# Writing the token numbers into the routing row one pipeline pass later, in the router step instead of the residual step

## The chip, the core and the metric

The kernel runs on one core of a Trainium2 chip. The metric is the device time in microseconds from start to end of one execution. The core has five engines that matter here, each with its own instruction queue that is worked off strictly in order: PE (TensorE, matrix products and transposes), DVE (VectorE), ACT (ScalarE), POOL (GpSimd, which also issues the indirect DMAs) and SP (SyncE, which only issues DMAs). Engines wait for each other and for DMAs through semaphores; a wait holds back everything queued behind it on that engine.

## What is computed

A transformer block on 8 sequences of 256 tokens with 256 features: layer norm, attention with 16 heads and one shared key and value head, residual sum, a second layer norm, a router, and a mixture of 64 experts of which each token uses 8.

```
x   = x + attention(layernorm(x)) @ w_proj.T + b_proj
h   = layernorm(x)
p   = softmax(h @ router.T)            # 64 experts
top_v, top_i = top_k(p, 8)
for each expert e:
    y    = (silu(gate_e(h)) * up_e(h)) @ down_e.T
    out += comb[:, e] * y               # comb = top_v where e was chosen
x   = x + out
```

## The kernel before

**Two phases.** In phase 1 each of the 8 blocks (one sequence, 256 tokens, two tiles of 128) goes through attention and router, and ends as 256 *routing rows*. A routing row has 256 normalised features, the token's number (column ID) and 64 expert probabilities (columns PR), 321 values in all. Each row is scattered by indirect DMA to 8 places in the DRAM buffer `rows`, one region per expert: 8 scatters per tile, 16 per block, 128 in all, issued by POOL in `send` (L504). In phase 2 the tiles of each expert are read back (`xt<-rows`), go through the expert's matrices, and the products are added to the output by indirect DMA with the token number read from column ID as index (L523).

**The software pipeline of phase 1.** `run_phase1` is a list of steps written out by hand; every engine runs through the same list and does its own part of each step. The loop variable p is called a pass here. In pass p the scores and softmax of block p are computed, the projection and residual sum of block p-1, the router of block p-2, and the scatters of block p-3 (its last six of eight parts; the first two parts of block p-2 follow at the end of the pass). The blocks after attention use two buffers by parity: `row_sb[:, b % 2]` holds the routing rows of block b until its 16 scatters have been read out, and is then filled again for block b+2. Each scatter adds 16 to the semaphore `sent[b % 2][tile]` when it has landed.

**The steps that matter**, in the order of one pass p:

- ACT `x_norm(p+1)` and `row_norm(p-2)` (L578): the normalised features are written into `xn` and into `row_sb`. `row_norm` waits until the scatters of block p-4, which used the same half of `row_sb`, have landed.
- DVE `rotate(p+1, 0)` (L719, L724: `rot_a`, `rot_b`), for which POOL `rotary_sum(p+1, 0)` waits (L487).
- POOL `send(p-3, 2)` to `send(p-3, 5)`, two scatters each, in between.
- DVE `top(p-2)` (L786, `neg_top`), then `normal`, `choose` (L793 to L806), `slots` (L811 to L819); the last instruction of `slots`, L819 `slot_ix`, lets POOL start the scatters of that block.
- POOL `rotary_sum(p+1, 1)`, `bias(p)` (L494), `send(p-3, 6)`.
- DVE `add_up(p-1)`: L734 writes the residual sum x2, then the DVE waits for the scatters of block p-3, writes the token number into `row_sb` (L738), and adds 256 to the counter `token` (L740).
- SP `store(p-1)` and `clear(p)`: a store of x2 and 8 zero fills of 321 KB, released by L734.
- POOL `send(p-3, 7)`: the last two scatters of block p-3 stand in the list behind `add_up(p-1)`. POOL does not wait for the DVE here.
- DVE `keep_even(p, 3)` (L700, `pT`), `row_moments` (L744), four `peak` steps (L692, `neg_max`), `root` (L759 to L779, ending in `shift`, for which ACT waits in `x_norm` and `row_norm`). PE's `scores(p, 5)` (L919) waits for the L700 of `keep_even(p, 3)`.
- POOL `send(p-2, 0)` and `send(p-2, 1)`.

`dve.drain()` makes the DVE finish what it has begun, since a following instruction reads what an earlier one wrote.

Of the kernel before, what the change touches and what calls it, by code (L numbers as in the profile page):

```python
# [10 lines left out]
I32 = mybir.dt.int32  # L11
# [3 lines left out]
B, S, D = 8, 256, 256  # L15
T = B * S
NT = S // P
# [4 lines left out]
E, TOPK, F = 64, 8, 128  # L22
# [16 lines left out]
ID, PR = D, D + 1  # L39
# [29 lines left out]
def wait(eng, sem, value):  # L69

    if isinstance(value, int) and value <= 0:
        return
    eng.wait_ge(sem, value)


def moe_block(nc, x, wqkv, wproj, bproj, wrouter, wexpert, cos_t, sin_t, consts, out, rows, acc1, acc2):
    acc = (out, acc1, acc2)
    with ExitStack() as ctx:
        def sb(name, shape, dt=F32):
            return ctx.enter_context(nc.sbuf_tensor(name, shape, dt))  # L80

        def sem(name):
            return ctx.enter_context(nc.semaphore(name))
# [46 lines left out]
        token = sb("token", [P, NT])  # L130
        row_sb = sb("row_sb", [P, 2, NT, ROW])
# [63 lines left out]
        sent = [[sem(f"sent{p}{t}") for t in range(NT)] for p in range(2)]  # L195
# [16 lines left out]
        def nothing(*_):  # L212
            pass
# [462 lines left out]
        def _(dve):  # L676
            v = nc.vector
# [50 lines left out]
            def add_up(b):  # L728
                dve.wait_ge(proj_ready, b + 1)
                dve.wait_ge(xb_ready, b + 1)  # L730

                wait(dve, x2_stored[b % 2], b // 2 * 16)
                wait(dve, xn2_ready, b - 1)
                v.tensor_tensor(x2[:, b % 2, :, :], psM[0][:].rearrange("p (t n) -> p t n", t=NT), xb[:, b % 2, :, :],  # L734
                                ALU.add).then_inc(x2_ready, 1)
                for t in range(NT):
                    wait(dve, sent[b % 2][t], b // 2 * TOPK * 16)
                v.tensor_copy(row_sb[:, b % 2, :, ID].bitcast(I32), token[:])  # L738
                dve.drain()
                v.tensor_scalar(token[:], token[:], float(S), None, ALU.add)  # L740

            def moments(source, c0):
                for t in range(NT):
# [38 lines left out]
            def top(b):  # L782
                dve.wait_ge(logits_ready, b + 1)

                wait(dve, exp_ready, b)
                v.reduce_max(neg_top[:], psM[0][:, 0:NT * E].rearrange("p (t e) -> p t e", t=NT), AX.X,  # L786
                             negate=True).then_inc(top_ready, 1)

            def choose(b, part):
                pr = row_sb[:, b % 2, :, PR:PR + E]  # L790
                if part == 0:
                    dve.wait_ge(exp_ready, b + 1)
                    v.reciprocal(esum[:], esum[:])  # L793
                    dve.drain()
                    v.tensor_tensor(pr, eprob[:], esum[:].unsqueeze(2).to_broadcast([P, NT, E]), ALU.mult)
                    dve.drain()
                    for t in range(NT):
                        v.max(top8[:, t, :], pr[:, t, :])
                if part == 1:
                    dve.drain()  # L800
                    for t in range(NT):
                        v.match_replace(marked[:, t, :], top8[:, t, :], pr[:, t, :], -1.0)
                    dve.drain()

                    wait(dve, rank_ready, b)
                    v.tensor_scalar(chosen[:], marked[:], 0.0, None, ALU.is_lt).then_inc(chosen_ready, 1)  # L806
# [17 lines left out]
            for part in range(3):  # L824
                root(-3, part)
            run_phase1(peak=peak, keep_even=keep_even, normal=normal, rotate=rotate, add_up=add_up, row_moments=row_moments,
                       x_moments=x_moments, root=root, top=top, choose=choose, slots=slots)


# [352 lines left out]
```

## Time and profile before

| | us |
|---|---|
| runs | 679.4, 686.52, 684.71 (median 684.71) |
| profiled execution, own time | 683.73 |
| its span in the trace | 681.5 |
| first and last scatter of phase 1 begin | 86.12 and 321.86 |
| busy: PE 505.0, DVE 289.1, ACT 278.2, POOL 394.9 | of 681.5 |

The profiled execution's own time is 2.2 us longer than its span. Phase 1 takes the first 324 us, up to the landing of the last scatter; the rest is phase 2. An engine's busy share says little by itself: in phase 1 all four engines work in a ring, and the question is which wait holds the ring up once per pass.

### The profile page before, as it was taken

To read this page: it belongs to the slowest core of one execution; us is meant where nothing else is said; L and a number is where in the kernel's file an instruction comes from. 1 tells how busy PE (TensorE), PEld (TensorE's weight loads), DVE (VectorE), ACT (ScalarE), POOL (GpSimd) and SP (SyncE) were. 2 spreads that over 40 slices of the span, in tenths; PEclk is the share of its full clock that TensorE was granted. 3 is DMA by queue.
4 is the path that set the end of the run, shared out by engine and by line. 5 is a ranking of instruction groups with operands and counts; after the bars stand their busy time and mean duration, and the time that the engine had idled before them with its cause. 6 is when DMAs were issued, how large, how long until landed. Compare 5 with 4: busy or idle time off the path is not lost.

```text
span 681.5 us, 12711 instructions
## 1 busy us (share of the span) xinstructions
PE 505.0 (74%) x3181; PEld 359.9 (53%) x3181; DVE 289.1 (42%) x910; ACT 278.2 (41%) x695; POOL 394.9 (58%) x336
## 2 busy tenths in 40 slices
PE   6899997795949488625798879797979878577700
PEld 3455654362616255312686767676757656456500
DVE  3577886684847477540132223222223222223300
ACT  2687885573737365210243334333334332122200
POOL 1201238264553764777187888878788878654630
PEclk9999999796969799956899989999999998797855
DMA  8914294729181755873599999999999999998767
GB/s 285 332 31 146 57 252 150 217 73 269 59 257 65 221 179 177 251 273 134 159 191 244 269 242 269 249 263 247 268 259 252 275 220 246 234 237 220 168 108 162
DMA packets 93373, 139.84 MB, mean 205 GB/s; under 512 B 9488, under 2 KB 77328, under 8 KB 92816
## 3 DMA queue, kind: packets, MB, share of 16 engines
q1 hardware_dynamic: 62416, 88.11, 41.8%
q0 software_dynamic: 28752, 45.30, 33.1%
q10 hardware_dynamic: 2160, 5.90, 2.6%
q8 instruction: 19, 0.31, 0.2%
q14 instruction: 26, 0.21, 0.1%
HBM read 70.07 MB, written 73.40 MB: 211 GB/s over the span
## 4 chain that ended last, share of the span: by engine, by line
DMA 29%; PE 21%; issue 18%; POOL 17%; DVE 7%; DVEq 2%; ACT 2%; SPq 1%; POOLq 1%; ACTq 0%
DMA acc<-y,xt 14%; POOL rows L504 7%; POOL acc L523 6%; DMA xt<-rows 6%; PE psS L919 5%; PE psS L1105 4%; DMA rows<-row_sb,slot_ix 4%; DMA out_dram<-y,xt 3%; PE psS L923 2%; DMA out_dram<-acc 2%; PE psS L937 2%; POOL out_dram L523 2%; PE psO L963 1%; PE psM L996 1%; PE psM L1096 1%
## 5 line engine op out<-in xcount | busy, mean ns | idle before, releaser
L523 POOL DMA_INDIRECT acc<-y,xt x114 | 176.9, 1552 | 62.1 <-issue 28.8
L1105 PE MATMUL psS<-xtT,w_sb 128*128 128x256 f32 (+1 forms) x712 | 156.1, 365 | 0.9 <-issue 0.4
L504 POOL DMA_INDIRECT rows<-row_sb,slot_ix x128 | 123.5, 965 | 54.6 <-issue 43.3
L1105 PEld LDWEIGHTS psS<-xtT,w_sb 128*128 128x128 f32 x712 | 123.0, 201 | 15.1 <-issue 3.8
L875 DVE TENSOR_TENSOR hid<-gate,psS 128x256 f32<-128x256 f32 (+1 forms) x89 | 34.1, 384 | 184.0 <-ACT gate L663 178.7
L558 ACT ACTIVATE probs<-psS,neg_max 128x128 f32<-128x128 f32 (+1 forms) x256 | 85.2, 441 | 54.5 <-DVE neg_max L692 54.2
L1096 PE MATMUL psM<-consts_sb,xt 128*128 128x128 f32 x306 | 53.5, 293 | 59.3 <-DMA xt<-rows 58.9
L919 PE MATMUL psS<-kbd,qT 64*128 64x512 f32 x192 | 58.0, 681 | 46.7 <-DVE pT L700 44.0
L648 ACT COPY xtT<-psM 128x512 f32<-128x512 f32 (+1 forms) x89 | 46.7, 526 | 107.6 <-PE psM L1096 106.5
L1096 PEld LDWEIGHTS psM<-consts_sb,xt 128*128 128x128 f32 x306 | 35.3, 146 | 86.9 <-DMA xt<-rows 60.3
L487 POOL TENSOR_TENSOR qk<-rot_a,rot_b 128x272 f32<-128x272 f32 x16 | 12.5, 778 | 113.7 <-DVE rot_b L724 113.6
L523 POOL DMA_INDIRECT out_dram<-y,xt x39 | 60.6, 1554 | 29.2 <-DVE y L881 17.8
L663 ACT ACTIVATE gate<-psS 128x256 f32<-128x256 f32 (+1 forms) x89 | 31.4, 353 | 104.1 <-PE psS L1105 94.3
L692 DVE TENSOR_REDUCE neg_max<-psS 128x2 f32<-128x512 f32 (+1 forms) x96 | 61.4, 682 | 14.9 <-PE psS L923 14.6
L1116 PE MATMUL psS<-w_sb,hid 128*128 128x256 f32 x178 | 56.1, 398 | 0.4 <-DVE hid L875 0.2
L937 PE MATMUL psS<-consts_sb,probs 128*128 128x128 f32 x384 | 49.4, 274 | 0.1
L937 PEld LDWEIGHTS psS<-consts_sb,probs 128*128 128x128 f32 x384 | 43.5, 141 | 5.4 <-issue 1.8
L919 PEld LDWEIGHTS psS<-kbd,qT 64*128 64x128 f32 x192 | 15.5, 195 | 58.2 <-DVE pT L700 45.6
L881 DVE TENSOR_SCALAR y<-psS,pcol 128x256 f32<-128x256 f32 x89 | 43.0, 483 | 3.8 <-PE psO L1116 1.4
L869 DVE COPY pcol<-xt 128x2 f32 (+2 forms) x89 | 16.3, 184 | 66.5 <-DMA xt<-rows 56.6
L896 PE MATMUL psS<-mask_bf,ones_bf 128*128 128x512 bf16 x103 | 27.0, 423 | 19.0 <-DMA rows<-row_sb,slot_ix 11.1
L567 ACT COPY pT<-psS 128x512 f32<-128x512 f32 x48 | 29.0, 609 | 22.5 <-PE psS L937 22.4
(130 smaller groups left out, 603.4 us busy)
## 6 DMA issues: line engine op xcount, KB each, us to landing
w_sb<-wexpert SPq DMA_DIRECT2D x74, 384.0 KB, 5.3
rows<-zeros SPq DMA_DIRECT2D x64, 321.0 KB, 6.6
xt<-rows SPq DMA_DIRECT2D x64, 321.0 KB, 4.5
w_sb<-wexpert ACTq DMA_DIRECT2D x15, 384.0 KB, 5.6
acc<-zeros SPq DMA_DIRECT2D x18, 256.0 KB, 5.7
out_dram<-acc POOLq DMA_DIRECT2D x4, 1024.0 KB, 9.8
xt<-rows SPq DMA_DIRECT2D x25, 160.5 KB, 4.0
x_sb<-x SPq DMA_DIRECT2D x8, 256.0 KB, 3.9
```

The source lines that it names most:

```text
L504: nc.gpsimd.indirect_dma_start(rows, bass.IndirectOffsetOnAxis(ap=slot_ix[:, par, t, k:k + 1], axis=0), row_sb[:, par, t, :], None).then_i ...
L523: nc.gpsimd.indirect_dma_start(acc[ACC_OF[j]], bass.IndirectOffsetOnAxis(ap=xt[:, j, a, ID:ID + 1].bitcast(U32), axis=0), y[:, j, a, :], N ...
L558: last = nc.scalar.activation(probs[:, u % 4, k * nk:(k + 1) * nk], psS[u % 4][:, k * nk:(k + 1) * nk], ACT.Exp, bias=neg_max[:, u % 4, k: ...
L648: nc.scalar.copy(xtT[:, j % 2, :, 0:nsub * P], psX[j % 2][:].rearrange("p (c n) -> p c n", c=2)[:, :, 0:nsub * P]).then_inc(xtT_ready, 1)
L692: v.reduce_max(neg_max[:, u % 4, 0:nh], psS[u % 4][:].rearrange("p (h k) -> p h k", h=nh), AX.X, negate=True).then_inc(max_ready, 1)
L875: v.tensor_tensor(hid[:, j % 2, 0:nsub * P], gate[:, j % 2, 0:nsub * P], psG[j % 2][:, SLOTS:SLOTS + nsub * P], ALU.mult).then_inc(hid_rea ...
L881: v.tensor_scalar(y[:, j, 0, :], psY[0][j % 2][:, 0:D], pcol[:, j, 0:1], None, ALU.mult).then_inc(y_dve, 1)
L919: mm(psS[u % 4][:].rearrange("p (h k) -> p h k", h=nh), qT[r, b % 2, c, t * P:(t + 1) * P], kbd[r, b % 2, 2 * pair:2 * pair + nh, 0:nk], s ...
L937: last = tp(psS[u % 4][:, to * P:(to + 1) * P], probs[:, u % 4, k * P:(k + 1) * P], ident)
L1096: last = tp(psX[j % 2][:, c * S + a * P:c * S + (a + 1) * P], xt[:, j, a, c * P:(c + 1) * P], ident)
L1105: last = mm(psG[j % 2][:, gu * SLOTS:gu * SLOTS + nsub * P], w_sb[:, j, c * 2 * F + gu * F:c * 2 * F + (gu + 1) * F], xtT[:, j % 2, c, 0:n ...
L1116: last = mm(psY[a][j % 2][:, 0:D], hid[:, j % 2, a * P:(a + 1) * P], w_sb[:, j, 4 * F:4 * F + D], start=True, stop=True)
```

## The change

The wait for the scatters, the write of the token number and the increment of the counter leave `add_up` and come behind the `reduce_max` in `top`. `top(b)` runs one pass after `add_up(b)`. A drain stays behind the residual sum, since `row_moments` reads it; the drain between the write and the increment moves along. So there is one drain more per block. The functions `moments` to `top` are unchanged otherwise; the diff is cut there.

```
             def add_up(b):
...
                 v.tensor_tensor(x2[:, b % 2, :, :], psM[0][:].rearrange("p (t n) -> p t n", t=NT), xb[:, b % 2, :, :],
                                 ALU.add).then_inc(x2_ready, 1)
-                for t in range(NT):
-                    wait(dve, sent[b % 2][t], b // 2 * TOPK * 16)
-                v.tensor_copy(row_sb[:, b % 2, :, ID].bitcast(I32), token[:])
                 dve.drain()
-                v.tensor_scalar(token[:], token[:], float(S), None, ALU.add)
...
             def top(b):
                 dve.wait_ge(logits_ready, b + 1)
                 wait(dve, exp_ready, b)
                 v.reduce_max(neg_top[:], psM[0][:, 0:NT * E].rearrange("p (t e) -> p t e", t=NT), AX.X,
                              negate=True).then_inc(top_ready, 1)
+                for t in range(NT):
+                    wait(dve, sent[b % 2][t], b // 2 * TOPK * 16)
+                v.tensor_copy(row_sb[:, b % 2, :, ID].bitcast(I32), token[:])
+                dve.drain()
+                v.tensor_scalar(token[:], token[:], float(S), None, ALU.add)
```

The DVE's queue at the residual step of block 3, in pass 4, before (drains are not listed; `sent10` and `sent11` are the semaphores of the two tiles of the odd blocks, here with the value that the scatters of block 1 reach):

```order
L819 CAST slot_ix<-slot 128x16
L700 COPY pT<-psS 128x512 [waits pv_done,pT_in]
L734 TENSOR_TENSOR x<-psM,xb 128x512 [waits x2_stored1,xn2_ready,xb_ready,proj_ready]
L738 CAST row_sb<-token 128x2 [waits sent11,sent10]
L740 TENSOR_SCALAR token<-token 128x2
L700 COPY pT<-psS 128x512 [waits pv_done,pT_in]
L744 BN_STATS stats<-x 128x6 x2
L692 TENSOR_REDUCE neg_max<-psS 128x2 [waits probs_ready,scores_ready] x4
```

and the same place now:

```order
L821 CAST slot_ix<-slot 128x16
L700 COPY pT<-psS 128x512 [waits pv_done,pT_in]
L734 TENSOR_TENSOR x<-psM,xb 128x512 [waits x2_stored1,xn2_ready,xb_ready,proj_ready]
L700 COPY pT<-psS 128x512 [waits pv_done,pT_in]
L740 BN_STATS stats<-x 128x6 x2
L692 TENSOR_REDUCE neg_max<-psS 128x2 [waits probs_ready,scores_ready] x4
```

The wait on `sent` no longer stands between the residual sum and the copy for which PE waits.

The router step of the same block 3, in pass 5, now:

```order
L782 TENSOR_REDUCE neg_top<-psM 128x2 [waits exp_ready,logits_ready]
L787 CAST row_sb<-token 128x2 [waits sent11,sent10]
L789 TENSOR_SCALAR token<-token 128x2
L707 RECIPROCAL rden<-psM 128x16 [waits attnT_in,back_in]
L709 TENSOR_TENSOR attn<-psM,rden 128x256
L700 COPY pT<-psS 128x512 [waits pv_done,pT_in]
L795 RECIPROCAL esum<-esum 128x2 [waits exp_ready]
```

The two instructions and the wait, with the same values as before, stand between `neg_top` and the attention's normalising. The queues of PE, ACT and POOL are the same as before, row for row.

## Rows read from the trace of the kernel before

**Rows 1.** Waits of the DVE: waiting instruction, releaser: total, times, longest.

```profile
DVE row_sb L738 <- DMA rows<-row_sb,slot_ix: 33.6, 5, 8.4
```

**Rows 2.** DVE in time order, pass 2: start, duration, instruction, [idle before].

```profile
85.63 0.68 DVE L734 TENSOR_TENSOR x<-psM,xb 128x512 f32<-128x512 f32 x1
86.23 0.16 DVE L738 CAST row_sb<-token 128x2 int32<-128x2 f32 x1
86.46 0.17 DVE L740 TENSOR_SCALAR token<-token 128x2 f32<-128x2 f32 x1
86.57 0.69 DVE L700 COPY pT<-psS 128x512 f32<-128x512 f32 x1
...
94.85 0.16 DVE L779 SCALAR_TENSOR_TENSOR shift<-mv,rstd 128x4 f32<-128x4 f32 x1
...
100.67 0.44 DVE L719 TENSOR_TENSOR rot_a<-psM,cos_sb 128x272 f32<-128x272 f32 x1 [0.85 <-issue]
```

**Rows 3.** DVE in time order, passes 3 to 6.

```profile
114.04 0.68 DVE L734 TENSOR_TENSOR x<-psM,xb 128x512 f32<-128x512 f32 x1
...
122.76 0.17 DVE L738 CAST row_sb<-token 128x2 int32<-128x2 f32 x1 [8.04 <-DMA rows<-row_sb,slot_ix]
...
138.09 0.44 DVE L719 TENSOR_TENSOR rot_a<-psM,cos_sb 128x272 f32<-128x272 f32 x1 [0.85 <-issue]
...
151.46 0.68 DVE L734 TENSOR_TENSOR x<-psM,xb 128x512 f32<-128x512 f32 x1
...
175.41 0.44 DVE L719 TENSOR_TENSOR rot_a<-psM,cos_sb 128x272 f32<-128x272 f32 x1 [0.85 <-issue]
...
188.78 0.68 DVE L734 TENSOR_TENSOR x<-psM,xb 128x512 f32<-128x512 f32 x1
...
213.14 0.44 DVE L719 TENSOR_TENSOR rot_a<-psM,cos_sb 128x272 f32<-128x272 f32 x1 [1.51 <-PE psM L996]
...
226.51 0.68 DVE L734 TENSOR_TENSOR x<-psM,xb 128x512 f32<-128x512 f32 x1
...
244.83 1.95 DVE L779 SCALAR_TENSOR_TENSOR shift<-mv,rstd 128x4 f32<-128x4 f32 x1
```

**Rows 4.** DVE in time order, pass 8.

```profile
284.17 0.17 DVE L738 CAST row_sb<-token 128x2 int32<-128x2 f32 x1 [1.39 <-DMA rows<-row_sb,slot_ix]
```

**Rows 5.** The chain that ended last: start, duration, what; pass 5.

```profile
191.59 6.13 DMA rows<-row_sb,slot_ix
```

**Rows 6.** PE in time order, pass 4.

```profile
151.60 1.13 PE L919 MATMUL psS<-kbd,qT 64*128 64x512 f32 x4 [1.40 <-DVE pT L700]
...
161.19 2.08 PE L919 MATMUL psS<-kbd,qT 64*128 64x512 f32 x4 [8.13 <-DVE pT L700]
```

**Rows 7.** Stretch, length, busy PE, PEld, DVE, ACT, POOL (count), PEclk, DMA share, GB/s.

```profile
85.60:100.60 15.00, 13.68 (x131) 8.08 (x130) 12.23 (x38) 12.27 (x32) 6.02 (x6) 1.00 0.93 255
151.40:175.40 24.00, 15.35 (x127) 8.67 (x128) 12.57 (x38) 11.06 (x29) 8.68 (x10) 0.79 0.68 201
```

**Rows 8.** ACT in time order, pass 2.

```profile
96.05 1.08 ACT L578 ACTIVATE row_sb<-x,shift,rstd 128x256 f32<-128x256 f32 x2
```

**Rows 9.** The scatters, line 504: durations, and time to landing.

```profile
L504 POOL DMA_INDIRECT rows<-row_sb,slot_ix x128: 955/960/1187, 86.1 to 321.9; - x128
...
DMA to landing us min/median/max: 2.5/3.4/9.0
```

**Rows 10.** POOL in time order, passes 5 and 7 to 10.

```profile
176.45 0.76 POOL L487 TENSOR_TENSOR qk<-rot_a,rot_b 128x272 f32<-128x272 f32 x1 [13.63 <-DVE rot_b L724]
...
250.74 0.96 POOL L504 DMA_INDIRECT rows<-row_sb,slot_ix  x1 [0.30 <-issue]
...
261.74 0.96 POOL L504 DMA_INDIRECT rows<-row_sb,slot_ix  x1 [10.05 <-DVE slot_ix L819]
...
299.02 0.96 POOL L504 DMA_INDIRECT rows<-row_sb,slot_ix  x1 [0.30 <-DVE slot_ix L819]
...
321.86 0.96 POOL L504 DMA_INDIRECT rows<-row_sb,slot_ix  x1 [0.30 <-issue]
```

More of the change, by code:

```diff
@@ L735, in add_up @@
                                 ALU.add).then_inc(x2_ready, 1)
-                for t in range(NT):
-                    wait(dve, sent[b % 2][t], b // 2 * TOPK * 16)
-                v.tensor_copy(row_sb[:, b % 2, :, ID].bitcast(I32), token[:])
                 dve.drain()
-                v.tensor_scalar(token[:], token[:], float(S), None, ALU.add)
             def moments(source, c0):
@@ L787, in top @@
                              negate=True).then_inc(top_ready, 1)
+                for t in range(NT):
+                    wait(dve, sent[b % 2][t], b // 2 * TOPK * 16)
+                v.tensor_copy(row_sb[:, b % 2, :, ID].bitcast(I32), token[:])
+                dve.drain()
+                v.tensor_scalar(token[:], token[:], float(S), None, ALU.add)
             def choose(b, part):
```

## The prediction

> **What bounds the kernel now.** I read the list of waits first, then the DVE in order of time around the longest of them, then the same stretch on PE, POOL and ACT. The DVE stands 33.6 us in all before line 738, the write of the token number, in 5 pieces of up to 8.4, for scatters that have not landed [rows 1]. In pass 3 the residual sum L734 begins at 114.04 and the write follows at 122.76 after 8.04 us of nothing [rows 3]; the piece in pass 8 is 1.39 [rows 4]. That leaves 33.6 - 1.39 = 32.2 for the four others, in passes 3, 4, 5 and 6.
>
> The reason lies in the list of steps: the last two scatters of block p-3 stand behind `add_up(p-1)` in POOL's order, and the DVE waits inside `add_up(p-1)` for them to land. In pass 5 the last of them is issued at 191.59 and lands 6.13 later, at 197.72 [rows 5], 8.94 after that pass's L734 at 188.78 [rows 3]. The chain that ended last runs through this landing, so the stall is on the path. What waits behind the DVE shows it too: PE waits 8.13 us for the copy L700 behind the stall, and its four matmuls L919 then take 2.08 us instead of 1.13 [rows 6]. The granted clock over that stretch is 0.79, against 1.00 in pass 2, where the DVE waits for no scatter since none is outstanding [rows 7]. Pass 2 is therefore the model of a pass without the stall: it already has the attention, the router of block 0, six scatters and the zero fills.
>
> **The change, part by part.**
>
> *The wait leaves `add_up`.* I compare the same stretch, from the start of L734 to the start of the next `rot_a` L719, at which POOL and the next pass hang. In pass 2 it is 100.67 - 85.63 = 15.04 [rows 2]. In passes 3, 4 and 5 it is 24.05, 23.95 and 24.36 [rows 3], so 9.01 + 8.91 + 9.32 = 27.2 too long. Pass 6 has no `rotate`; from L734 to L779 `shift` it takes 244.83 - 226.51 = 18.32 [rows 3], against 9.22 in pass 2 [rows 2], so 9.1 too long. Together 36.3. This is more than the 32.2 of bare idle time because the slow matmuls behind the stall go with it. The bounds: 32.2, if only the idle time goes, and 36.3; I take 36.3, since pass 2 shows the whole stretch.
>
> *The piece in pass 8* (1.39) is worth nothing: POOL's first scatter of block 7 begins at 299.02 with the 0.30 that lies between any two scatters [rows 10], so POOL is still busy with block 6 when the DVE is done.
>
> *The pair of instructions moves.* It takes 86.57 - 86.23 = 0.34 from its first start to the start of what follows [rows 2]. In `top` it adds these 0.34 ahead of `normal`, `choose` and `slots`, on an engine that has little idle time there.
>
> *One drain more per block.* Without a drain L738 starts 0.08 before L734 ends (85.63 + 0.68 = 86.31 against 86.23); with one, L740 starts 0.07 after L738 ends (86.39 against 86.46) [rows 2]. So a drain costs 0.15. `add_up` loses the pair but keeps a drain: L700 would start at 86.31 + 0.07 = 86.38 instead of 86.57, which gives back 0.19 of the 0.34. Net +0.15 per pass; the passes 2 to 7 lie on the path to the first scatter of block 5: 6 x 0.15 = 0.9. Bounds: nothing, and 6 x 0.34 = 2.0.
>
> *The wait in its new place* costs nothing: `top(b)` waits for the scatters of block b-2, and ACT's `row_norm(b)`, ahead of it in the same pass, waits for the same ones. Behind `top` the writing of the probabilities is covered too. `neg_top` has signalled ACT before the wait.
>
> *What is late next.* First POOL. It idles 13.63 before `rotary_sum` in pass 5 [rows 10]; 9.0 less leaves 4.6, so it keeps up with the shorter passes. From the end of pass 6 it scatters without pause up to 250.74, and then waits 10.05 for `slot_ix` of block 5 [rows 10]. That run starts 27.2 earlier less 5 drains, 26.5, and ends at 250.74 + 0.96 + 0.30 - 26.5 = 225.5. The DVE would let the first scatter of block 5 start at 261.74 - 36.3 + 0.9 = 226.3. The DVE still comes last, by 0.8. From there to the last scatter at 321.86 POOL has 48 scatters to issue, and the whole row moves by 35.4. Phase 2 starts on their landing and does the same work as before.
>
> **Sum.** 683.73 (own time of the profiled execution) - 36.3 + 0.9 = 648.3. The profiled execution is 1.0 below the median 684.71 of the runs, so against the median it would be 649.3. If something of the gain is still missed, it is on the side of POOL: the 1.95 that L779 takes in pass 6, against 0.16 in pass 2 [rows 2, 3], stands outside my stretches and would go only if its neighbour on POOL moves; POOL's floor allows 0.8 of it. I say 648.
>
> **A rule against it.** While the DVE stands, POOL issues its scatters alone; afterwards the DVE works beside it. All 128 scatters take 955 to 1187 ns on POOL, with a median of 960 [rows 9], and the six of pass 2 lie beside a DVE that is busy 12.23 of 15.00 us [rows 7]. So a working DVE does not slow them down here, and I add nothing. The Trainium skill, "SBUF — State Buffer", section "SBUF: two separate sides", says the opposite of some DVE instructions: while one runs in a two-port mode, as an fp32 copy within SBUF does, GpSimd cannot write the descriptors of its DMAs. By its figures (some 620 ns alone, some 3100 beside such a copy) a scatter could take 2.5 us more; as an estimate from that page, ten of them in a pass would be 25 us, 11 over POOL's slack, and the time some 45 us above the old one in four passes instead of 36 below it. No row here shows it. As a mechanism of this kernel, priced from rows, it is the second rival.
>
> **Rivals.**
>
> *The wait comes back on ACT (12%).* `row_norm(p-2)` waits for the same scatters one pass earlier than `top`. In pass 2 it begins at 96.05, 10.42 after L734 [rows 2, 8]. The last scatter lands 8.94 after L734 in pass 5 [rows 3, 5]. That leaves 1.5 us, and only because the landing hangs on POOL and on the zero fills, which keep their distance from L734. With the longest landing of all, 9.0 [rows 9], instead of 6.13, it would be 11.8, and ACT would wait 1.4; in four passes 5.6, so 654. If POOL also slips by 1 us per pass, 658. Against it: the landings in question are those under the zero fills already.
>
> *POOL gets slower beside the DVE (2%), the case in which it ends slower.* The place is the ten scatters that POOL issues within the stretch L734 to `rot_a` of pass 4, 8.68 us of work [rows 7]. POOL has 13.63 of slack in a pass now [rows 10]; the change does no harm until a scatter costs 0.46 more (4.6 / 10), and loses from 1.36 more (13.63 / 10). The nearest row for a held instruction is L779 with 1.95 instead of 0.16 [rows 2, 3], 1.8 more. At that price a pass has 18 us more of POOL, 4.3 over the slack, 13 in three passes; the run of pass 6 would be 18 longer against 10.05 of slack [rows 10], 8 more: 684 + 21 = 705. The 1187 ns of the slowest scatter speak against it.
>
> *The gain is covered by something else (3%).* Another wait takes the 8 us, for example PE's or a load's, and less than 6.8 (1%) is left: 677 to 686. Against it speaks pass 2, which has all of these and takes 15.04.
>
> *More goes than I count (3%)*: below 643, if phase 2 happens to fall in its quick form; the runs before reach from 679.4 to 686.52, 5.3 below and 1.8 above their median.
>
> **How the numbers follow.** The forecast has 80%, with a range of its own from 643 to 653: 648 with the term of 4.1 (32.2 instead of 36.3) upwards, the 0.8 of POOL's floor downwards, and the spread of the runs on both sides. The range reaches up into the first rival and ends at 656; down to 642. Faster by more than 1%, which is about what a measurement of this kernel can tell from no change, is the forecast, the first rival and the low case: 95%. Within 1%: 3%. Slower by more than 1%: 2%.
>
> **What the profile of the changed kernel would show.** The wait of the token write for scatters is gone, and no other wait for `rows<-row_sb` on DVE or ACT in phase 1 has taken its place. The stretch from the residual sum to `rot_a` is 15.0 to 15.3 in passes 3 to 5 as in pass 2, at a granted clock near 1.00. POOL's idle time before `rotary_sum` falls from 13.6 to about 4.6, and the 10.05 before block 5 to about 1. The last scatter begins near 286.5 instead of 321.86, and from it to the end it takes as long as before. I am wrong if ACT's `row_norm` shows idle time ended by a scatter, if a scatter takes much over 960 ns on POOL, or if phase 2 takes longer than its 360 us by more than the runs vary.

## The result, and the profile after

The changed kernel takes 648.61 us (median of 4 runs, 644.98 to 649.92) against 684.79 before (4 runs). The ratio is 0.947, with a 95% interval from 0.942 to 0.953: 36 us less, where 648 was forecast. The profiled execution took 649.22, its span is 647.0.

The waits of the DVE in the whole execution, in total, times, longest:

```profile
DVE hid L877 <- ACT gate L663: 179.6, 82, 4.5
DVE pcol L871 <- DMA xt<-rows: 57.7, 26, 24.4
DVE neg_max L692 <- PE psS L925: 11.6, 14, 5.7
...
DVE rot_a L719 <- PE psM L998: 7.5, 8, 4.1
DVE pT L700 <- PE psS L939: 7.2, 7, 3.0
```

The wait of the token write, 33.6 us before [rows 1], is not there any more. The waits that are left are those of the trace before: the two large ones lie in phase 2. The DVE in order of time, pass 3 and the router step of pass 4 (start, duration, instruction, idle time before it and what ended it):

```profile
114.91 0.68 DVE L734 TENSOR_TENSOR x<-psM,xb 128x512 f32<-128x512 f32 x1
115.75 0.69 DVE L700 COPY pT<-psS 128x512 f32<-128x512 f32 x1 [0.16 <-issue]
...
124.09 0.16 DVE L775 SCALAR_TENSOR_TENSOR shift<-mv,rstd 128x4 f32<-128x4 f32 x1
...
129.91 0.44 DVE L719 TENSOR_TENSOR rot_a<-psM,cos_sb 128x272 f32<-128x272 f32 x1 [0.85 <-issue]
...
132.61 0.28 DVE L782 TENSOR_REDUCE neg_top<-psM 128x2 f32<-128x128 f32 x1
132.80 0.16 DVE L787 CAST row_sb<-token 128x2 int32<-128x2 f32 x1
133.04 0.19 DVE L789 TENSOR_SCALAR token<-token 128x2 f32<-128x2 f32 x1
133.14 0.26 DVE L707 RECIPROCAL rden<-psM 128x16 f32<-128x16 f32 x1
...
143.26 0.68 DVE L734 TENSOR_TENSOR x<-psM,xb 128x512 f32<-128x512 f32 x1
```

From the residual sum L734 to `rot_a` L719 it is 129.91 - 114.91 = 15.00, as in pass 2 before [rows 2], where it was 24.05 [rows 3]. The next residual sum follows 28.35 after this one (143.26 - 114.91); before it was 151.46 - 114.04 = 37.42 [rows 3]. The pair stands behind `neg_top` L782 without any idle time, and takes 133.14 - 132.80 = 0.34. The busy time by stretch, passes 2, 4 and 5 (length, PE, PEld, DVE, ACT and POOL busy, granted clock, DMA share, GB/s):

```profile
86.40:101.50 15.10, 13.73 (x132) 8.12 (x131) 12.19 (x36) 12.30 (x32) 6.03 (x6) 1.00 0.93 259
143.20:158.20 15.00, 13.27 (x126) 7.77 (x127) 12.15 (x36) 10.88 (x29) 8.68 (x10) 1.00 0.96 278
171.60:186.60 15.00, 13.29 (x127) 7.80 (x128) 11.43 (x34) 10.85 (x29) 8.65 (x10) 1.00 0.97 280
```

The granted clock over the stretch is 1.00, the 2.4 GHz level, where it was 0.79 [rows 7]. The matmuls behind the copy L700 take 1.13 again, where they took 2.08 behind the stall [rows 6]; PE in pass 4:

```profile
143.40 1.13 PE L921 MATMUL psS<-kbd,qT 64*128 64x512 f32 x4 [1.38 <-DVE pT L700]
...
144.84 1.13 PE L921 MATMUL psS<-kbd,qT 64*128 64x512 f32 x4
```

POOL, from pass 4 to the last scatter:

```profile
130.94 0.75 POOL L487 TENSOR_TENSOR qk<-rot_a,rot_b 128x272 f32<-128x272 f32 x1 [4.67 <-DVE rot_b L724]
...
220.82 1.27 POOL L494 TENSOR_TENSOR xb<-xb,bias_sb 128x512 f32<-128x512 f32 x1 [1.86 <-DMA xb<-x]
...
227.33 0.96 POOL L504 DMA_INDIRECT rows<-row_sb,slot_ix  x1 [0.30 <-issue]
...
262.79 0.96 POOL L504 DMA_INDIRECT rows<-row_sb,slot_ix  x1 [0.30 <-DVE slot_ix L821]
...
286.77 0.96 POOL L504 DMA_INDIRECT rows<-row_sb,slot_ix  x1 [0.30 <-issue]
```

Its idle time before `rotary_sum` is 4.67 instead of 13.63 [rows 10]. The last scatter begins at 286.77, 35.1 before its old place [rows 10], and 360.2 us from the end of the span, against 359.6. So all of the gain lies in phase 1. Two waits are new or larger. POOL waited 1.86 for the load of xb ahead of its last `bias`, and ACT's `row_norm` of block 5, behind the residual sum of pass 6, waited for a scatter:

```profile
210.23 1.09 ACT L578 ACTIVATE row_sb<-x,shift,rstd 128x256 f32<-128x256 f32 x2 [2.50 <-DMA rows<-row_sb,slot_ix]
```

### The profile page after: what moved, and what is told of

Read it like the earlier page. It is cut to its first block, busy times and chain, and to the rows that moved or that the text cites. A ratio compares the mean times of both kernels' runs of the same rounds, so it can differ in the third digit from the quotient of the medians.

```text
span 647.0 us, 12719 instructions
## 1 busy us (share of the span) xinstructions
PE 503.4 (78%) x3181; PEld 361.2 (56%) x3181; DVE 287.3 (44%) x910; ACT 276.9 (43%) x695; POOL 394.8 (61%) x336
## 4 chain that ended last, share of the span: by engine, by line
DMA 29%; PE 25%; issue 14%; DVE 11%; POOL 9%; DVEq 5%; ACT 3%; SPq 1%; POOLq 1%; ACTq 1%
DMA acc<-y,xt 13%; DMA xt<-rows 8%; PE psS L1107 6%; DMA out_dram<-y,xt 4%; POOL acc L523 4%; PE psS L921 4%; POOL rows L504 3%; DVE neg_max L692 3%; PE psS L939 2%; PE psM L998 2%; DMA out_dram<-acc 2%; PE psM L1098 2%; POOL out_dram L523 2%; DMA rows<-row_sb,slot_ix 2%; PE psS L925 2%
## 5 line engine op out<-in xcount | busy, mean ns | idle before, releaser
L1107 PE MATMUL psS<-xtT,w_sb 128*128 128x256 f32 (+1 forms) x712 | 160.2, 372 | 0.7 <-issue 0.4
L1107 PEld LDWEIGHTS psS<-xtT,w_sb 128*128 128x128 f32 x712 | 124.9, 204 | 15.4 <-issue 3.2
L1098 PEld LDWEIGHTS psM<-consts_sb,xt 128*128 128x128 f32 x306 | 35.1, 144 | 83.6 <-DMA xt<-rows 58.3
L921 PE MATMUL psS<-kbd,qT 64*128 64x512 f32 x192 | 54.2, 640 | 16.8 <-DVE pT L700 14.2
L487 POOL TENSOR_TENSOR qk<-rot_a,rot_b 128x272 f32<-128x272 f32 x16 | 12.4, 778 | 86.8 <-DVE rot_b L724 86.7
L1118 PE MATMUL psS<-w_sb,hid 128*128 128x256 f32 x178 | 57.6, 408 | 0.3 <-DVE hid L877 0.2
L898 PE MATMUL psS<-mask_bf,ones_bf 128*128 128x512 bf16 x103 | 28.7, 442 | 19.8 <-DMA rows<-row_sb,slot_ix 12.4
L1118 PEld LDWEIGHTS psS<-w_sb,hid 128*128 128x128 f32 x178 | 34.3, 206 | 5.3 <-issue 0.9
```

What stands on the lines that cost most here:

```text
L921: mm(psS[u % 4][:].rearrange("p (h k) -> p h k", h=nh), qT[r, b % 2, c, t * P:(t + 1) * P], kbd[r, b % 2, 2 * pair:2 * pair + nh, 0:nk], s ...
L1098: last = tp(psX[j % 2][:, c * S + a * P:c * S + (a + 1) * P], xt[:, j, a, c * P:(c + 1) * P], ident)
L1107: last = mm(psG[j % 2][:, gu * SLOTS:gu * SLOTS + nsub * P], w_sb[:, j, c * 2 * F + gu * F:c * 2 * F + (gu + 1) * F], xtT[:, j % 2, c, 0:n ...
L1118: last = mm(psY[a][j % 2][:, 0:D], hid[:, j % 2, a * P:(a + 1) * P], w_sb[:, j, 4 * F:4 * F + D], start=True, stop=True)
```

## The experiments

Phase 1 is told below as the time from the first scatter's start to the last one's, the rest as that from there to the end of the span; both come from one profiled execution each. The kernels were run in four sets (after; a to d; e to g; h and i), each with runs of before on the same chip beside it, and each ratio is to the before of its set.

| kernel | time (us) | ratio to before [95%] | phase 1 | rest |
|---|---|---|---|---|
| before | 684.79; 683.31; 682.48; 684.23 in the four sets | | 235.7 | 359.6 |
| after | 648.61 | 0.947 [0.942, 0.953] | 199.8 | 360.2 |
| a: only the wait stays in the residual step | 683.74 | 0.999 [0.995, 1.002] | 235.0 | 358.5 |
| b: three buffers, nothing moved | 651.13 | 0.953 [0.949, 0.956] | 201.9 | 361.7 |
| c: one step later | 682.75 | 0.999 [0.995, 1.002] | 235.9 | 358.1 |
| d: at the end of the same pass | 651.80 | 0.951 [0.946, 0.957] | 203.6 | 361.6 |
| e: PE kept busy in the stall | 681.49 | 0.998 [0.995, 1.000] | 235.1 | 361.6 |
| f: before, zero fills early | 671.39 | 0.982 [0.978, 0.986] | 224.4 | 359.8 |
| g: after, zero fills early | 648.23 | 0.948 [0.945, 0.952] | 199.1 | 360.2 |
| after, beside e to g | 645.74 | 0.946 [0.943, 0.950] | 200.8 | 354.4 |
| h: after, xb first | 649.43 | 0.950 [0.946, 0.953] | 199.3 | 360.2 |
| i: after, xb first, three buffers | 645.63 | 0.943 [0.940, 0.947] | 199.6 | 359.8 |
| after, beside h and i | 650.07 | 0.951 [0.948, 0.955] | 200.5 | 357.8 |

**a: the wait alone.** The kernel after, with the wait back in `add_up`, while write and increment stay in `top`.

```
                                 ALU.add).then_inc(x2_ready, 1)
+                for t in range(NT):
+                    wait(dve, sent[b % 2][t], b // 2 * TOPK * 16)
                 dve.drain()
```

> The kernel after, but with the wait for the old scatters back in the residual step, behind the residual sum; the write of the token number and the increment stay in the router step. Theory (the wait is the whole cost): the DVE idles 4 times some 8 us there as before, so 33 to 36 us above the kernel after: 682 to 686, ratio to before 0.995 to 1.005. Rival (the place of the two written instructions matters, the wait would be met anyway): about 650.

It took 683.74, the time of before. The DVE's wait is back, now put down to the copy behind it:

```profile
DVE pT L700 <- DMA rows<-row_sb,slot_ix: 34.4, 4, 8.9
```

The two instructions cost and bring nothing by their place; it is the wait that was worth 36 us.

**b: the same place, but a wait for older scatters.** The kernel before, with three buffers for the routing rows and for the scatter indices, and a pair of semaphores for each; the diff is cut to the rows' buffer and the wait.

```
-        row_sb = sb("row_sb", [P, 2, NT, ROW])
+        row_sb = sb("row_sb", [P, 3, NT, ROW])
...
-                    wait(dve, sent[b % 2][t], b // 2 * TOPK * 16)
-                v.tensor_copy(row_sb[:, b % 2, :, ID].bitcast(I32), token[:])
+                    wait(dve, sent[b % 3][t], b // 3 * TOPK * 16)
+                v.tensor_copy(row_sb[:, b % 3, :, ID].bitcast(I32), token[:])
```

> The kernel before with write and wait in their old place in the residual step, but three buffers instead of two for the routing rows and the scatter indices, so that the wait is for the scatters of block b-3, issued a pass earlier. Theory (what counts is which scatters are waited for): the idle time before the write is gone, 647 to 650, the 0.15 us per pass of the extra drain not paid. Rival (the stretch behind the residual sum is long for other reasons, or the change's place matters): above 670.

It took 651.13, just above the forecast and with an interval that overlaps that of after. The DVE in pass 3:

```profile
114.00 0.68 DVE L734 TENSOR_TENSOR x<-psM,xb 128x512 f32<-128x512 f32 x1
114.59 0.16 DVE L738 CAST row_sb<-token 128x2 int32<-128x2 f32 x1
...
129.01 0.44 DVE L719 TENSOR_TENSOR rot_a<-psM,cos_sb 128x272 f32<-128x272 f32 x1 [0.85 <-issue]
```

The write stands in its old place and follows at once; the stretch to `rot_a` is 15.01. So what counts is which scatters are waited for, and neither the router step nor the order of the DVE. Phase 1 is 2.1 longer than in after mainly because POOL waited 3.9 for its last load of xb here, 2.0 more than in after.

**c and d: how much later is late enough.** Wait, write and increment are a step of their own, in c behind `keep_even(p, 3)`, in d behind `root(p-1, 2)`.

```
                 do(keep_even, p, 3)
+                do(number, p - 1)        # c
...
                 do(root, p - 1, 2, first=-1)
+                do(number, p - 1)        # d
```

> Wait and write come one step later than before, behind the copy pT (L700) for which PE waits, ahead of the statistics. Theory: the last scatter still lands 8.6 to 8.9 us after the residual sum, so the DVE idles 4 times 7.2 to 7.5 instead of 8.05; PE gets its copy before the stall, so the 0.86 us of waiting for slow matmuls goes too. 4 x (0.7 + 0.9) = 6 us faster than before: 676 to 680. Rival (the clock or PE's wait behind the copy carries most of the cost): 650 to 660.

> Wait and write stand behind the last step of the root (shift) at the end of the pass, 9.4 us after the residual sum, when the last scatter has just landed (8.3 to 8.9 us after it). Theory: wait met or nearly met, 648 to 652, within 1% of the kernel after; ACT is released before it. In pass 6 some 0.5 to 1 us may be left, since the landing there took up to 10.1 us. Rival (only the router step a pass later is late enough): 655 to 665.

c brought nothing: 682.75, where 676 to 680 was expected. Pass 3, first the DVE, then PE:

```profile
115.51 0.69 DVE L701 COPY pT<-psS 128x512 f32<-128x512 f32 x1 [0.16 <-issue]
124.63 0.17 DVE L789 CAST row_sb<-token 128x2 int32<-128x2 f32 x1 [8.43 <-DMA rows<-row_sb,slot_ix]
```

```profile
116.26 1.13 PE L923 MATMUL psS<-kbd,qT 64*128 64x512 f32 x4
...
127.22 3.68 PE L941 MATMUL psS<-consts_sb,probs 128*128 128x128 f32 x16 [7.34 <-ACT probs L559]
132.03 2.08 PE L923 MATMUL psS<-kbd,qT 64*128 64x512 f32 x4 [1.14 <-DVE pT L701]
```

PE got its copy before the stall, as expected, and its L923 ran in 1.13. But then it stood 7.34 for ACT, which stood for the DVE, and came out of it slow: 3.68 for 16 transposes, which take 1.97 at full clock in the trace before, and 2.08 for the next L923. The idle time hardly shrank either: the scatter landed later in this execution (9.8 us after the residual sum instead of 8.6), and the DVE's waits for scatters sum up to 33.6 as before, of which 31.9 lie in passes 3 to 6, against 32.2. The slow matmuls were moved, not removed: without its idle time the stretch is 16.79 in pass 3 and 16.67 in pass 4. Only in pass 5, where L923 took 1.13 again behind slow transposes, is it 15.19. The expectation that 0.9 us a pass would go with the early copy was wrong.

d took 651.80, which its interval does not tell apart from after. The DVE reaches its wait 9.4 us behind the residual sum and finds it nearly met:

```profile
125.21 0.17 DVE L789 CAST row_sb<-token 128x2 int32<-128x2 f32 x1 [0.84 <-DMA rows<-row_sb,slot_ix]
```

In passes 3 to 6 the DVE idled 2.1 us there in all. So a wait is late enough where the last scatter has landed, 8.3 to 10.3 us behind the residual sum in these traces; the router step, where the write follows 15.7 to 17.9 us behind it in the passes 3 to 6 of after, has room to spare.

**e: the slow clock by itself.** The kernel before, stall and all, with 30 matmuls on PE ahead of its wait.

```
+                if w == 5 and 3 <= b <= 6:
+                    pe.wait_ge(slots_ready, b - 1)
+                    for _ in range(30):
+                        mm(psM[1][:], ones_bf[:], mask_bf[:].rearrange("p h k -> p (h k)"), start=True, stop=True)
```

> The kernel before, stall and all, with 30 matmuls of 128x512 bf16 into a free PSUM bank on PE in passes 3 to 6, ahead of its wait for the copy behind the stall (some 6.6 us of work at full clock). Theory: the granted clock over L734 to rot_a stays near 1.00 instead of 0.79, the four L919 behind the stall take 1.13 instead of 2.08 us, the idle time of the DVE for the scatters stays at 33 us, and the stretch shortens from 24.0 to about 23.1: 4 x 0.9 = 3.6 us faster than before, 679 to 681. Rival (the slow matmuls cost nothing, the 4.1 us term is something else): same time as before, stretch still 24.0.

The time is 1.0 below before, with an interval that holds no change at all (0.995 to 1.000): of the whole time this decides nothing. The single passes say more. PE in pass 5, and then in pass 4:

```profile
192.84 6.42 PE L917 MATMUL psM<-mask_bf,ones_bf 128*128 128x512 bf16 x29
200.92 1.13 PE L923 MATMUL psS<-kbd,qT 64*128 64x512 f32 x4 [1.66 <-DVE pT L700]
```

```profile
153.18 6.42 PE L917 MATMUL psM<-mask_bf,ones_bf 128*128 128x512 bf16 x29
163.15 2.08 PE L923 MATMUL psS<-kbd,qT 64*128 64x512 f32 x4 [3.55 <-DVE pT L700]
```

The stall was not covered evenly. In pass 5 PE stood 1.66 after the last added matmul, and its L923 took 1.13; in pass 4, where the scatter landed late, it stood 3.55 and its L923 took 2.08. The DVE in both, and then in pass 5 of the kernel before:

```profile
162.06 0.17 DVE L738 CAST row_sb<-token 128x2 int32<-128x2 f32 x1 [9.84 <-DMA rows<-row_sb,slot_ix]
...
191.20 0.68 DVE L734 TENSOR_TENSOR x<-psM,xb 128x512 f32<-128x512 f32 x1
199.80 0.19 DVE L738 CAST row_sb<-token 128x2 int32<-128x2 f32 x1 [7.93 <-DMA rows<-row_sb,slot_ix]
...
214.19 0.44 DVE L719 TENSOR_TENSOR rot_a<-psM,cos_sb 128x272 f32<-128x272 f32 x1 [1.51 <-PE psM L1000]
```

```profile
197.82 0.17 DVE L738 CAST row_sb<-token 128x2 int32<-128x2 f32 x1 [8.36 <-DMA rows<-row_sb,slot_ix]
```

In pass 5 the stretch from L734 to `rot_a` is 22.99, of which 7.93 idle for the scatter: 15.06 without it. In the kernel before it is 24.36 - 8.36 = 16.00 in that pass; 8.36 is its piece of idle time, the longest of [rows 1]. At full clock the rest of the stretch is as short as in pass 2. The other passes of e go the same way: without the idle time the stretch is 15.63 in pass 3, where L923 took 1.70, and 16.47 in pass 4, where it took 2.08; in pass 6 (to `shift`, 9.2 in pass 2) it is 9.45 with 1.13, against 10.25 with 2.08 in the kernel before. So the 0.9 us per pass beyond the idle time go with the slow matmuls. In this execution phase 1 got only 0.6 shorter, since the waits of passes 3 to 6 sum up to 33.2 instead of 32.2, and the one of pass 4, 9.84, took back more than pass 5 won. Why the scatter landed late there is open.

**f and g: why the last scatter lands so late.** The zero fills of a pass are issued at its start, behind the row norm.

```
                 do(load_x, p + 3, first=2)
+                do(clear, p)
...
                 do(store, p - 1)
-                do(clear, p)
...
             def clear(b):
+                wait(sp, xn2_ready, b - 1)
```

> The kernel before, but the 8 zero fills of a pass are issued at its start, behind the row norm, instead of behind the store of the residual sum; they no longer run beside the last scatters. Theory (the stall is issue plus landing, and the landing is long because of the zero fills): the last scatter of the pair lands 2.6 to 3.5 us after its issue instead of 5.5 to 6.1, the stall falls from 8.0 to about 5, 4 x 3 = 12 us faster: 670 to 675. Rival (the landing time does not hang on the zero fills): 682 to 686.

> The kernel after with the same shift of the zero fills. Theory: what is left of waits for scatters (2.5 us on ACT in pass 6) and for the load of xb (1.9 us on POOL) goes, but POOL issues scatters without a pause from pass 6 on, so at most the 1.9 us of POOL's wait are won: 1 to 2 us below the kernel after, 645 to 648. Rival (zero fills now beside the scatters of the pass's first half slow these or the loads): 1 to 4 us above it.

f took 671.39, within the 670 to 675 expected. The DVE in pass 3:

```profile
114.72 0.68 DVE L735 TENSOR_TENSOR x<-psM,xb 128x512 f32<-128x512 f32 x1
...
120.54 0.17 DVE L739 CAST row_sb<-token 128x2 int32<-128x2 f32 x1 [5.14 <-DMA rows<-row_sb,slot_ix]
...
135.88 0.44 DVE L720 TENSOR_TENSOR rot_a<-psM,cos_sb 128x272 f32<-128x272 f32 x1 [0.85 <-issue]
```

The wait falls from 8.04 [rows 3] to 5.14. The residual sum begins at 114.72, the write at 120.54, 5.8 later instead of 8.7. POOL issues the last scatter 2.81 after the residual sum in both (117.53 here, 116.85 in the trace before), so the difference is landing time: 2.9 us of it came from the zero fills that ran beside the scatters. The stall that is left still slows PE (the granted clock is 0.84 in pass 4, and without the idle time the stretch of pass 3 is 16.02), and the time won is a third of what the change wins.

On the kernel after the same shift brought nothing, where 1 to 2 us were expected (g: 648.23, between the medians of after in this table, with an interval that overlaps theirs). Its phase 1 is 199.1, 0.7 to 1.7 shorter, but the first scatter begins at 90.18 instead of 86.4 to 86.9, and so the last at 289.29 instead of 286.8 to 287.7. Why the first passes got longer was not followed up; in h it is the same (89.06), in i, with the loads in the order of h, it is not (86.46).

**h and i: what bounds phase 1 now.** In h the load of xb comes ahead of the zero fills in SP's queue; i has the three buffers of b too.

```
-                do(load_xb, p)
...
                 do(store, p - 1)
+                do(load_xb, p + 1)
                 do(clear, p)
```

> The kernel after with the load of xb for the next pass ahead of the 8 zero fills, and nothing else. POOL's wait for xb goes, ACT's wait of 2.5 to 3.1 us for a scatter in pass 6 stays. Since both chains met before block 7 in the kernel after, the last scatter should begin at most 0.5 us earlier: same time as after.

> The kernel after with two things more: the load of xb for the next pass is issued ahead of the 8 zero fills instead of behind them, and the routing rows have three buffers. Theory (two waits of about 2 us are what is left and lie on two chains that end together): POOL's 1.9 to 2.6 us for xb and ACT's 2.5 to 3.1 us for a scatter in pass 6 both go, the last scatter begins 2 us earlier than in the kernel after (some 285 instead of 286.8 to 287.7), and the time falls by 2 us, at the edge of what 5 rounds tell. Rival (POOL's own work sets the end): no change.

h is as fast as after (649.43 against 650.07). POOL's wait for xb is gone, ACT's is not:

```profile
ACT row_sb L578 <- DMA rows<-row_sb,slot_ix: 2.8, 1, 2.8
```

In i both are gone. But in h and in i POOL then waits for the DVE ahead of the first scatter of block 6, first h, then the waits of i:

```profile
249.18 0.96 POOL L504 DMA_INDIRECT rows<-row_sb,slot_ix  x1 [1.75 <-DVE slot_ix L821]
```

```profile
POOL rows L504 <- DVE slot_ix L821: 1.9, 2, 1.6
```

So what POOL wins at xb it gives back at block 6: from the first scatter to that of block 5 it is 138.5 us in h and 138.8 in i, against 140.4 in after, and the waits of 1.75 and 1.59 follow. In g, where the wait for xb is gone too, it is 1.38. Two chains end together there, POOL's row of scatters and the DVE's router steps, and taking one wait off POOL's does not move the end. Nor does ACT's wait hold the DVE there: `slot_ix` of block 6 begins 159.3 us after the first scatter in i and 159.4 in after.

In i the last scatter begins 199.6 us after its first, against 199.8 to 200.8 in three executions of after. By the whole time it is 4.4 below after on the same chip (0.943 [0.940, 0.947] against 0.951 [0.948, 0.955]), but its phase 1 can explain at most 1 of these, and the rest of phase 2 differs by up to 6 us between executions of one kernel. I take i for no slower, and leave open whether it is faster.

## Why the prediction was right

**The stall and its cause** were read rightly. The wait was worth the whole gain (a), and it hung on which scatters it was for (b). The zero fills' share in it, which the prediction only mentioned, is 2.9 of 8.0 us (f).

**The size, 36.3.** Between L734 of pass 3 and that of pass 6 the trace before has 226.51 - 114.04 = 112.47 [rows 3], the trace after 200.01 - 114.91 = 85.10: 27.4 less, where three stretches of 9.0, 8.9 and 9.3 were counted, 27.2. In pass 6 it is 209.20 - 200.01 = 9.19 from L734 to `shift`, as in pass 2, where it was 18.32. Pass 2 was a good model for a pass without the stall. Taking 36.3 and not the idle time of 32.2 was right, and e shows the reason in pass 5: at full clock the stretch without its idle time is 15.06, at the reduced clock 16.00. By the idle time alone the forecast would have been 652.

**The added drain, 0.9, was not seen.** The passes from L734 to L734 take 28.35, and 15.04 + 13.37 (from `rot_a` to L734 in pass 4 before, 138.09 to 151.46 [rows 3]) would be 28.41. The pair costs its 0.34 in `top` as forecast; in the residual step the copy L700 begins 0.84 after L734 instead of 0.94, and `rot_a` begins no later for it. The first scatter of block 0 came 0.8 later than before (86.95 against 86.12), which is as much as was put down for all passes; but it begins at 86.5 in e, which has the pair in its old place, and at 86.4 and 86.8 in two other executions of after, so the drain is not shown to be the cause.

**Who comes last before block 5 was forecast wrongly, at little cost.** The DVE was to come last at 226.3, POOL to be ready at 225.5. In fact the first scatter of block 5 begins at 227.33, with no wait for `slot_ix`; POOL came last, because it waited 1.86 for the load of xb. I had checked POOL's work but not its own wait for a load that stands behind 8 zero fills in SP's queue. The DVE was early. Three of its rows, and the first scatter of block 6:

```profile
209.20 0.16 DVE L775 SCALAR_TENSOR_TENSOR shift<-mv,rstd 128x4 f32<-128x4 f32 x1
...
223.80 0.17 DVE L821 CAST slot_ix<-slot 128x16 uint32<-128x16 f32 x1
...
246.35 0.23 DVE L821 CAST slot_ix<-slot 128x16 uint32<-128x16 f32 x1
```

```profile
247.63 0.96 POOL L504 DMA_INDIRECT rows<-row_sb,slot_ix  x1 [0.30 <-issue]
```

The DVE would have let block 5 start at 224.8 (223.80 plus the 0.99 that lay between `slot_ix` and the scatter before), 1.5 ahead of the 226.3. The prediction left the 1.95 of `shift` in pass 6 standing, and it took 0.16. In return for the late start the longer pause before block 6 went, 0.95 in the trace before instead of the usual 0.30. So the last scatter begins at 286.77, where 286.5 was forecast. Block 5 started 1.0 later than forecast and a pause of 0.65 went; that the sum comes out within 0.3 is partly luck.

**A row was read wrongly, without harm.** The scatter at 299.02, which the prediction takes for the first of block 7, is the 14th of block 6: 19 scatters begin from there to 321.86, and a block has 16. The first of block 7 is this one:

```profile
302.89 0.96 POOL L504 DMA_INDIRECT rows<-row_sb,slot_ix  x1 [0.30 <-issue]
```

So POOL had more work left than was thought when the DVE was done, and the piece in pass 8 is worth nothing all the more.

**The first rival came true in one pass of four.** The prediction named an idle time of ACT's `row_norm` ended by a scatter as a sign of being wrong, and expected that no such wait takes the place of the old one. In pass 6 one did: ACT waited 2.5 us, since the last scatter took 7.3 to land instead of 6.1. The step that failed there is the margin of 1.5 us, which rested on the landings of the trace before. In passes 3 to 5 it was enough. The wait cost next to nothing, because POOL's row had slack against the DVE: 2.5 us before block 5 (224.8 against 227.33). Before block 6 only 0.2 was left of it: `slot_ix` ends at 246.58, a scatter followed that end by 0.82 in the trace before and in i, and POOL issued at 247.63. A second execution of after had a wait of 3.1 in this place, a third none, and their times do not tell them apart.

**The second rival did not.** The scatters on POOL, durations and landing:

```profile
L504 POOL DMA_INDIRECT rows<-row_sb,slot_ix x128: 956/960/1187, 86.9 to 286.8; - x128
...
DMA to landing us min/median/max: 2.5/2.8/7.3
```

They take 956 to 1187 ns with a median of 960, as before [rows 9], and those of passes 4 and 5 now lie beside a DVE that is busy 12.15 and 11.43 of 15.00 us. The lock that the Trainium skill describes in "SBUF — State Buffer", section "SBUF: two separate sides", for copies within SBUF is not seen on this mix of DVE instructions, most of which read PSUM or are very small; a long copy within SBUF was not tried.

**Phase 2** kept its length: 360.2 against 359.6. Over the profiled executions it ranges from 354.4 to 361.7 whatever the kernel, while phase 1 of after repeats within 1 us. In the three profiled executions of after the spread comes from phase 2; for the runs without a profile this is not shown.

## What to carry to other kernels

A wait belongs beside the first thing that it protects, and as late as the data allow: here a write that nobody needed for a pass pulled the wait for a DMA ahead of work that three engines stood for. To price such a stall, take a pass of the same trace in which it does not occur and compare whole stretches; the idle time alone leaves out what the stall does to the engines behind it. Then check the next waits in the same place, and not only on the engine that was held but on those that now run closer to their own loads.

## What was not expected of the hardware

The landing time of a scatter depends on what else is under way. The last one of a block took 5.5 to 6.1 us beside the zero fills in the trace before, 6.3 to 8.1 in b and d, 5.8 in pass 4 and 7.3 in pass 6 of after; and with the zero fills elsewhere the DVE behind it was released 2.9 us earlier (f). Why it is longer in b and d was not followed up.

PE came out of the stall in e at different clocks, though the same 6.4 us of work had been added to each pass. After 1.04 us without work in pass 6 and 1.66 in pass 5 its four L923 took 1.13, at a granted clock of 1.00, the 2.4 GHz level. After 1.85 us in pass 3 they took 1.70, at 0.63 in the mean. After 3.55 us in pass 4 they took 2.08, at 0.50, the 1.2 GHz level, as behind the whole stall in the trace before.
